# A fused 16-sequence two-layer transformer block: other constants, clock table and task order for the last two sequences

## The edit

Only what happens after tick 518 changes. `CLOCKS` gets other stretches; the last sequence's layer 1 attention gets 28 ticks in place of 27 and a key pass that follows the maxima by 18 steps in place of 13, with the constants that go with it; and within a tick the tasks of the `late` branches of all engines are permuted. No instruction of the arithmetic is added or removed.

What the clock tables unroll to (values of `g`, `h`, `k`; a dash is a pause). `k` has no work before 538, and `h` has none of its attention steps after 533 and no work at all after 541:

| before | after |
|---|---|
| g 518-520, h 518-520 | g 518-523, h 518-523 |
| g 521-522, h - | g 524-528, h - |
| g 523-524, h 521-522 | g 529-545, h 524-540 |
| g -, h 523-526 | (with k 524-540) |
| g 525-527, h 527-529 | g -, h 541-545, k 541-545 |
| g -, h 530-531 | k 548-553 alone |
| g 528-536, h - | k 554 on, h past its work |
| g 537, h 532, then h 533-548 | |
| k 535 on (work from 538), h past its work | |

```diff
-L1_TICKS = (28, 27)
+L1_TICKS = (28, 28)
-CLOCKS = (TICKS * NB + 6, (5, 3, 2), (2, 6, 0), (3, 5, 0), (9, 0, 11), (1, 17, 4))
+CLOCKS = (TICKS * NB + 6, (4, 4, 0), (2, 2, 0), (5, 0, 6), (17, 24, 30), (1, 35, 8))
-KEY_LAG = (14, 13)
-
-HEADS_AT = (8, 8)
-TURN_AT = (10, 9)
+KEY_LAG = (14, 18)
+
+HEADS_AT = (8, 10)
+TURN_AT = (10, 11)
-NA_LAG = (0, 1)
-VALUES_AT = (8, 7)
+NA_LAG = (0, 4)
+VALUES_AT = (8, 9)
```

One of the permuted late branches, that of the score banks' order; those of the projection banks, of POOL, ACT, DVE and PE are permuted in the same manner:

```diff
         if late(g) and r == 0:
+            second_keys(h, k, 0)
+            second_keys(h, k, 1)
+            second_tops(h, k, 0)
+            second_tops(h, k, 1)
             turned(g, 2, 1)
-            second_tops(h, k, 0)
             tops(g, 0, 0)
-            second_keys(h, k, 0)
-            second_tops(h, k, 1)
-            second_keys(h, k, 1)
```

More of the change, by code:

```diff
@@ L318, in pj_order @@
         if late(g) and r == 0:
+            second(h, k, 0)
             pairs("q", g, -1)
             values(h, k, 0)
+            second(h, k, 1)
+            values(h, k, 1)
             pairs("k", g, -1)
+            misc(g, h, k)
+        elif late(g) and r == 1:
             second(h, k, 0)
+            second(h, k, 1)
+            values(h, k, 0)
+            pairs("pv", g, 3)
+            values(h, k, 1)
+            misc(g, h, k)
+        elif late(g) and r == 2:
+            second(h, k, 0)
+            misc(g, h, k)
+            values(h, k, 0)
+            values(h, k, 1)
+            second(h, k, 1)
+            pairs("v", g, -1)
+        elif late(g) and r == 3:
+            second(h, k, 0)
+            values(h, k, 0)
             misc(g, h, k)
@@ L325, in pj_order @@
             second(h, k, 1)
[L326 to L345, removed]
         elif r == 0:
@@ L420, in score_order @@
             second_keys(h, k, 1)
+            second_tops(h, k, 0)
             second_tops(h, k, 1)
         elif late(g) and r == 2:
+            second_keys(h, k, 0)
+            second_tops(h, k, 0)
+            second_keys(h, k, 1)
+            tops(g, 0, 2)
+            second_tops(h, k, 1)
+        elif late(g) and r == 3:
             second_tops(h, k, 0)
@@ L426, in score_order @@
             second_keys(h, k, 1)
-            tops(g, 0, 2)
-        elif late(g) and r == 3:
             turned(g, 1, 0)
             tops(g, 0, 3)
[L431 to L434, removed]
         elif r == 0:
@@ L884, in tick @@
                 if late(g) and r == 0:
+                    small(g, h, k)
                     p, i = pair(g, 2)
@@ L887, in tick @@
                         scale_probs(i, p, 3)
-                    small(g, h, k)
                     p, i = pair(g, 1)
@@ L1102, in tick @@
                 if late(g) and r == 0:
-                    second_attention(h, k, 0)
                     p, i = pair(g, 2)
@@ L1109, in tick @@
                         exp0(i, p, 3)
-                    second_attention(h, k, 1)
+                    others(g, h, k)
+                    p, i = pair(g, 2)
+                    if i is not None:
+                        copy_turned(i, p, 3)
+                    p, i = pair(g, 0)
+                    if i is not None:
+                        exp0(i, p, 0)
+                    second_attention(h, k, 0)
                     p, i = pair(g, -1)
@@ L1113, in tick @@
                         copy_q(i, p)
[L1114 to L1120, removed]
+                    second_attention(h, k, 1)
                 elif late(g) and r == 1:
-                    second_attention(h, k, 0)
-                    others(g, h, k)
                     p, i = pair(g, 2)
@@ L1134, in tick @@
                 elif late(g) and r == 2:
+                    p, i = pair(g, 0)
+                    if i is not None:
+                        exp0(i, p, 1)
+                    p, i = pair(g, -1)
+                    if i is not None:
+                        values(i, p)
                     second_attention(h, k, 0)
@@ L1137, in tick @@
                     if i is not None:
-                        exp0(i, p, 1)
+                        exp0(i, p, 2)
                     others(g, h, k)
[L1140 to L1145, removed]
                     second_attention(h, k, 1)
@@ L1476, in tick @@
                 if late(g) and r == 0:
+                    norms(g)
                     p, i = pair(g, 1)
@@ L1499, in tick @@
                         invert_sums(i, p, 3)
+                    others(g, h, k)
                     norms(g)
                 elif late(g) and r == 2:
+                    p, i = pair(g, 0)
+                    if i is not None:
+                        invert_sums(i, p, 0)
+                    norms(g)
                     others(g, h, k)
+                    p, i = pair(g, 0)
+                    if i is not None:
+                        row_max0(i, p, 2)
                     second_attention(h, k, 0)
@@ L1506, in tick @@
                     if i is not None:
[L1507 to L1510, removed]
                         invert_sums(i, p, 1)
-                    p, i = pair(g, 0)
-                    if i is not None:
-                        row_max0(i, p, 2)
                 elif late(g) and r == 3:
-                    norms(g)
-                    others(g, h, k)
                     p, i = pair(g, 0)
@@ L1835, in tick @@
                 if late(g) and r == 0:
[L1836 to L1842, removed]
+                    second_keys(h, k, 0)
+                    second_turns(h, k, 0)
                     p, i = pair(g, -1)
@@ L1846, in tick @@
                     second_values(h, k, 0)
+                    second_keys(h, k, 1)
+                    second_turns(h, k, 1)
+                    second_values(h, k, 1)
+                    second_tops(h, k, 0)
+                    second_tops(h, k, 1)
+                    p, i = pair(g, 2)
+                    if i is not None:
+                        turn_probs(i, p, 1)
                     p, i = pair(g, -1)
@@ L1849, in tick @@
                         project_k(i, p)
+                    p, i = pair(g, 0)
+                    if i is not None:
+                        max_scores0(i, p, 0)
+                    others(g, h, k)
+                elif late(g) and r == 1:
+                    second_turns(h, k, 0)
                     second_keys(h, k, 0)
[L1851 to L1854, removed]
                     second_turns(h, k, 1)
-                    second_keys(h, k, 1)
-                elif late(g) and r == 1:
-                    second_tops(h, k, 0)
+                    second_values(h, k, 0)
                     p, i = pair(g, 3)
@@ L1861, in tick @@
                         pv0(i, p)
-                    second_turns(h, k, 0)
-                    second_keys(h, k, 0)
                     p, i = pair(g, 2)
@@ L1866, in tick @@
                         turn_probs(i, p, 2)
-                    second_values(h, k, 0)
                     second_keys(h, k, 1)
-                    second_turns(h, k, 1)
+                    second_tops(h, k, 0)
+                    second_values(h, k, 1)
                     second_tops(h, k, 1)
                     others(g, h, k)
-                    second_values(h, k, 1)
                 elif late(g) and r == 2:
-                    second_tops(h, k, 0)
                     second_turns(h, k, 0)
-                    second_tops(h, k, 1)
-                    second_turns(h, k, 1)
+                    others(g, h, k)
                     second_keys(h, k, 0)
                     second_values(h, k, 0)
+                    second_values(h, k, 1)
+                    second_tops(h, k, 0)
+                    second_turns(h, k, 1)
                     second_keys(h, k, 1)
+                    p, i = pair(g, -1)
+                    if i is not None:
+                        project_v(i, p)
                     p, i = pair(g, 0)
```

## The computation

```python
xn = _layernorm(x, axis=-1)
x = x + _L0_attn_ref(xn, ...) + _L0_ffn_ref(xn, ...)
xn = _layernorm(x, axis=-1)
x = x + _L1_attn_ref(xn, ...) + _L1_ffn_ref(xn, ...)
# L1 attention: two softmax maps of 8-wide heads, combined
o = o1 - lam * o2
ms = jnp.mean(jnp.square(o), axis=-1, keepdims=True)
o = o * jax.lax.rsqrt(ms + EPS) * ln_w + ln_b
```

## The kernel as it stood

| | |
|---|---|
| median of 3 runs | 2456.41 us (2455.2 to 2460.99) |
| profiled execution, its own time | 2456.76 us |
| its span in the trace | 2455.0 us |
| PE busy | 2290.9 us (93%) |
| DVE busy | 1845.9 us (75%) |
| ACT busy | 1844.6 us (75%) |
| POOL busy | 1451.4 us (59%) |
| chain that ended last | PE 68%, DVE 11%, ACT 10%, issue 5%, DMA 3% |

### One profiled run, no edit

How to read it: one execution, slowest core, us unless ns; L and a number is a source line. 1 busy time by engine, 2 the same in 40 slices (tenths; PEclk the granted TensorE clock), 3 DMA queues, 4 the chain that set the end, 5 groups by cost and what they waited for, 6 DMA issues and landing times.

```text
span 2455.0 us, 87807 instructions
## 1 busy us (share of the span) xinstructions
PE 2290.9 (93%) x35968; PEld 1201.2 (49%) x35968; DVE 1845.9 (75%) x5125; ACT 1844.6 (75%) x4195; POOL 1451.4 (59%) x1356
## 2 busy tenths in 40 slices
PE   7999999999999999999999999999999999999866
PEld 3555455455545545554454545545554554545321
DVE  5568697887878778787877868778787877868664
ACT  5877777877777787777877778787777877777534
POOL 6976474755657575574855647475574756647201
PEclk9999999999999999999999999999999999999867
DMA  3020020201102020020201002020020201002020
GB/s 103 3 58 3 7 58 7 54 7 33 32 7 58 7 54 7 13 52 7 58 3 45 20 7 58 7 54 7 20 46 7 58 3 46 19 3 58 2 57 5
DMA packets 59966, 70.81 MB, mean 29 GB/s; under 512 B 11056, under 2 KB 55344, under 8 KB 56368
## 3 DMA queue, kind: packets, MB, share of 16 engines
q1 hardware_dynamic: 59568, 65.21, 11.2%
HBM read 35.04 MB, written 29.36 MB: 26 GB/s over the span
## 4 chain that ended last, share of the span: by engine, by line
PE 68%; DVE 11%; ACT 10%; issue 5%; DMA 3%; POOL 1%; SPq 1%; ACTq 0%; POOLq 0%; DVEq 0%
PE pj L1599 18%; PE pj L1725 9%; PE sc L1663 9%; PE pj L1695 9%; DVE mx L1366 6%; PE pj L1619 5%; PE pj L1711 5%; PE sc L1680 5%; ACT pt L1049 4%; PE sc L1758 4%; PE sc L1772 4%; ACT pq L999 3%; PE pj L1589 2%; DVE pq L1313 1%; POOL pq L848 1%
## 5 line engine op out<-in xcount | busy, mean ns | idle before, releaser
L848 POOL TENSOR_SCALAR pq<-pq,rsum 128x128 f32<-128x128 f32 (+3 forms) x1024 | 1156.5, 1144 | 501.3 <-DVE rsum L1320 501.3
L1366 DVE TENSOR_REDUCE mx<-sc 128x2 f32<-128x1024 f32 x512 | 616.0, 1218 | 175.8 <-PE sc L1772 172.8
L1049 ACT ACTIVATE pt<-sc 128x1024 f32<-128x1024 f32 x512 | 513.2, 1026 | 166.8 <-PE sc L1758 161.9
L999 ACT ACTIVATE pq<-pq,mx 128x128 f32<-128x128 f32 (+3 forms) x1024 | 567.4, 564 | 17.3 <-DVE mx L1313 16.3
L1313 DVE CUSTOM_DVE_ANT_0 pq<-sc,relkey 128x128 f32<-128x128 f32 (+3 forms) x1024 | 450.4, 484 | 166.6 <-PE sc L1663 164.8
L1017 ACT ACTIVATE pt<-sc 128x384 f32<-128x384 f32 (+1 forms) x768 | 361.5, 530 | 75.8 <-PE sc L1680 74.7
L1663 PE MATMUL sc<-K,Q 64*128 64x128 f32 (+3 forms) x2048 | 361.5, 451 | 2.8 <-ACT pt L1017 0.8
L1695 PE MATMUL pj<-pt,v 128*32 128x128 f32 (+2 forms) x7168 | 305.8, 321 | 0.4
L1680 PEld LDWEIGHTS sc<-ident,pq 64*128 64x128 f32 x5120 | 209.7, 139 | 109.0 <-issue 63.1
L1599 PE MATMUL pj<-xnT,wqkv 128*32 128x512 f32 x2048 | 253.7, 610 | 4.6 <-ACT xnT L950 2.0
L1695 PEld LDWEIGHTS pj<-pt,v 128*32 128x32 f32 x7168 | 203.1, 110 | 79.1 <-issue 49.3
(11 more groups left out here) (117 smaller groups left out, 2932.0 us busy)
## 6 DMA issues: line engine op xcount, KB each, us to landing
scr_p<-y SPq DMA_DIRECT2D x160, 128.0 KB, 3.7
QS<-scr_p SPq DMA_DIRECT2D x30, 384.0 KB, 5.8
KS<-scr_p SPq DMA_DIRECT2D x30, 384.0 KB, 5.8
x_in<-in_L_attn_x SPq DMA_DIRECT2D x16, 256.0 KB, 2.9
scr_p<-tanh SPq DMA_DIRECT2D x32, 128.0 KB, 3.1
out_x<-xres SPq DMA_DIRECT2D x15, 256.0 KB, 2.3
QS<-nrow SPq DMA_DIRECT2D x180, 4.0 KB
wqkv<-in_L_attn_w_qkv SPq DMA_DIRECT2D x1, 1536.0 KB, 6.9
```

What stands on the lines that cost most here:

```text
L848: pool.tensor_scalar(rows, rows, rsum[:, row_slot(i, p), c:c + 1], None, ALU.mult).then_inc(s_scl, 1)
L999: act.activation(rows, rows, ACT.Exp, scale=-1.0, bias=mx0[:, row_slot(i, p), c:c + 1], accum_out=lsum[:, row_slot(i, p), c:c + 1]).then_i ...
L1049: act.activation(pt1[:, slot:slot + 2, :], sc_pairs[both // 2][:, :, :], ACT.Exp, scale=float(DS) ** -0.25).then_inc(s_exp1, 2)
L1366: dve.reduce_max(mx1[:, g % 2, n:n + 2 * NT + 1:2 * NT], sc_pairs[both // 2][:, :, :], AXIS.X).then_inc(s_mxd1, 2)
```

## A guess before measuring

PE was taken to bind the kernel almost to the end, but not where the change acts. 2456.4 us less 14.6 for the transfers plus 3 for the pause of `h` gave 2444.8, predicted as 2445 us, from 2432 to 2459.

## Measured

New time over old: 0.9974, so close to no change.

| | before | after |
|---|---|---|
| median of 8 runs | 2455.8 us (2453.36 to 2460.99) | 2449.37 us (2447.2 to 2451.43) |
| ratio | 1 | 0.9974, 95% interval 0.9965 to 0.9982 |
| span of the profiled execution | 2455.0 us | 2445.4 us |
| PE busy | 2290.9 us | 2289.5 us |

The kernel is 6.4 us faster: 0.26%, clear of the noise, and within 0.3%. The profiled execution after is one of the faster ones (its own time is 2447.2 us), so the two traces differ by 9.6 us and not by 6.4. One execution of the kernel before that was taken beside the experiments (3207.93 us, granted clock 0.65) and one of the kernel with the new late order to the end (2876.63 us, 0.75) are left out of every ratio.

The account below looks back on a forecast made before the run.

Parts of the forecast that it names:

- within 0.3%: Outcome class for the whole kernel: time within 0.3% of before, given a chance of 0.23.
- the handover: Last sequence passing from layer 0 to layer 1: scratch store and restacking loads, 14.6 us on the chain, nearly all expected to go.
- faster by over 0.3%: Outcome class for the whole kernel: faster than before by over 0.3%, given a chance of 0.64.
- The 14.6 us of store and restacking loads leave the path: Last sequence, layer 0 to 1: transfers of 2.37, 4.51 and 7.68 us nearly all leave the path, covered by attention.
- the ten ticks of attention that cover the transfers: The other sequence's attention, now beside the norm, projections, rotary embedding and transfers, expected to take nearly all 14.6 us off the path.
- The pause of `h` gives back 3 us.: Layer 0 output projection to transpose of normed rows, 23.4 us: half now runs with `h` paused, estimated to cost 3 us.
- The larger lag is about neutral: Last sequence's layer 1: five fewer steps sharing PE, five more with maxima alone at 1.23 us each, five more keys alone.
- granted clocks of 0.83 and 0.70: PE's clock between 2325 and 2375 us, where PE was read as busy only 33.6 of 50 us.
- The strongest way to the other side, 2463 us: Rival: the wait moves rather than goes, PE idles before the handover, and the lag adds reductions; slower had chance 0.13.
- The bare norm: Part of the 2463 us rival: the norm with nothing beside it leaves PE idle some 14 us before the handover.
- the lag's five reductions: Part of the 2463 us rival: the larger lag adds its five reductions, 6.2 us, at the end.

Follow-up runs that it names:

- the new late order to the end: Kernel after, with g advancing idly through ticks k 541 to 561, so the new late table orders the last sequence's layer 1: 2451.42 us, ratio 0.9983.

## Looking back

### Why the direction was right and the size was not

The prediction was 2445 us, 11.4 below the 2456.4 that it started from; the kernel took 2449.37, 6.4 below the 2455.8 measured beside it. The range of 2432 to 2459 held it, and the direction was right. Both are in part luck, since the time was won in a phase that the prediction called neutral, and not at the handover from which it took its gain. The likeliest outcome by its chances, faster by over 0.3%, just missed: the gain is 0.26%.

Terms used here: the common point is the start of the first of the last sequence's two layer-0 output projections, up to which the order of the work is alike. The first maximum is the start of that sequence's first layer-1 reduction (DVE L1366), the maxima phase runs from it to the end of the last such reduction, and the phase of keys alone from there to the end. The tail is what the sequence before the last still has to do once its attention steps are over: its last head groups, transposes and output projection. The pairing is how `g` and `h` advance together or pause up to `g` 536. The permuted order within a tick came with it in every run that had it.

**The main cause.** The time is won in the last 97 us, in the last sequence's layer 1 attention, and only by three parts of the change together: the longer lag, the tail beside the first maxima, and the pairing with the permuted order. Against before, the trace after has the maxima phase at 50.0 in place of 64.3 us and the phase of keys alone at 38.0 in place of 32.3. The longer lag alone moved 10.3 us out of the first and put 11.5 into the second, ratio 1.0002. The tail beside the first maxima alone gave 1.0002; both together on the old pairing 0.9992 (0.9983 to 1.0001), and 0.9995 (0.9986 to 1.0004) with the usual order behind the tail, as the change has it; pairing and tail at a lag of 13 gave 1.0000, and pairing and lag without the tail 1.0013. All three: 0.9974 (0.9965 to 0.9982). That the parts are needed together is shown by these times. Why the price of the lag fell from 11.5 to 5.7 us is shown only in part, as told under the clock.

**"The 14.6 us of store and restacking loads leave the path" (the term that was mis-sized).** They did leave it: no such transfer is in the chain after, and PE no longer waits for one. But the first maximum started at 88.1 in place of 89.3 us after the common point: 1.2 us, not 14.6, and that is no more than noise, as with the lag alone, on the old pairing, it came at 86.1. Two things were read wrongly. The length of a transfer on the chain was taken for idle time: from 2338.70 to 2357.64 us before, PE was busy 9.75 of 18.94 us, stood 5.36 us for the other sequence's last head norm and only 1.61 us for the transfers. And the ten ticks of attention that cover the transfers were not idle filler; before, they ran ahead of the handover, where PE was busy 20.1 of 25 us. From the transpose of the normed rows to the first maximum the kernel after takes 39.0 us in place of 31.3, and the other sequence's last output product started at 95.1 us from the common point in place of 81.2. From the common point to the first maximum PE was idle 19.9 us in place of 22.5. The step was right on where the wait goes and wrong in taking its length for the gain.

**"The pause of `h` gives back 3 us."** The price was put in the wrong place. The stretch from the output projection to the transpose of the normed rows fell by 12.3 us, from 23.4 to 11.1, since DVE did nothing else first; PE was busy 10.9 of the 11.1 us. Ahead of it, the output projection started 38.0 us after the common point in place of 34.7, so 3.3 us were given back there. Part of that is another cause: a DVE cast that takes 0.21 us took 3.14, beside a POOL memset that the new order had put there, with PE idle 3.70 us. Moved ahead, the memset left the cast at 0.21, and PE waited 0.87. But the projection still started at 37.6, with PE busy 2.6 us more at a lower granted clock (0.79 in place of 0.84), so how much of the 3.3 us is the memset's stays open; that kernel's ratio of 0.9965 (0.9952 to 0.9977) doesn't separate from the 0.9974 of the change.

**"The larger lag is about neutral."** True on the kernel before (1.0002). False as a term of this sum, as the other parts without it gave 1.0000. Three differences are in the traces. With a lag of 18 one value product stands between the maxima in place of two. DVE's timeline before, at the two products:

```profile
2398.91 2.36 DVE L1366 TENSOR_REDUCE mx<-sc 128x2 f32<-128x1024 f32 x2 [4.45 <-PE sc L1772]
...
2418.68 1.23 DVE L1366 TENSOR_REDUCE mx<-sc 128x2 f32<-128x1024 f32 x1 [5.07 <-PE sc L1772]
```

and after, at the one:

```profile
2400.94 1.23 DVE L1366 TENSOR_REDUCE mx<-sc 128x2 f32<-128x1024 f32 x1 [3.38 <-PE sc L1772]
```

DVE stands while PE does the product. Second, two head norms that stood ahead of reductions in DVE's order fall behind the last one. Third, the key pass no longer catches up with the transfer of the maxima, for which PE had waited 3.07 us, behind the last maximum, with new clocks and a lag of 13. The price is one more value product behind the last maximum: 5.7 us in the phase of keys alone with the whole change, 11.5 with the lag alone. Of the 5.8 us between the two, 4.0 are PE busy for longer at a lower granted clock (0.73 in place of 0.77), and 1.8 are idle time.

**What the sum left out: the clock.** The prediction named granted clocks of 0.83 and 0.70 and priced nothing by them. The feed-forward product of 128 matmuls took 3.70 us wherever the tail stood beside it and 5.37 to 6.30 where it didn't. This isn't more clock: over the maxima phase the granted clock was 0.67 with the change, 0.69 with the lag alone and 0.71 before. In the trace before, a stretch at the lower level, from 2368.7 to 2372 us, fell into the product; in the trace after, the product began when such a stretch had just ended. Why the stretches fall where they do isn't shown. The last three value products took 13.0 us after, 13.1 with the new late order to the end and 14.6 with the earlier memset, and 15.9 to 16.5 in all five runs with the lag but without one or both of the other two parts. The Trainium skill, "TensorE: Matmul & The Clock Gate", section "HAM oscillation — how this bites in real kernels", tells of a kernel in which PE's waits for DMA let the clock fall, so that the next burst of matmuls starts at the lower one. The trace before agrees at the handover: in the 5.36 us in which PE stood for a head norm the clock fell to the lower level, and the products that followed ran at a granted clock of 0.50, from 2348.5 to 2360 us. So does the run with tail and lag on the old pairing: PE stood 10.92 us for the transfers, and the clock was at 0.50 until 2358 us, 5 us after PE had started again. The length of the feed-forward product isn't explained by it: in that same run it took 3.70 us. For the last value products the cause of the higher clock isn't settled either: in that run the last one took 5.34 us in place of 3.64.

**The strongest way to the other side, 2463 us.** The bare norm didn't leave PE idle for 14 us, but for 0.2 of the 11.1 us from the projection to the transposes, and the lag's five reductions didn't add to the end. What came nearest is the change without the tail beside the first maxima, 2459.84 us: there the tail ran alone, and the first maximum started at 92.2 us.

**What stays open.** The shares of the three parts don't add up, so none has a size of its own. The pairing and the permuted order within a tick were never separated, so the third part may be either. The run with a lag of 13 kept four constants that belong to 18. The change's clocks on the old tables weren't tried. The order within a tick in the last phase may be worth up to 0.1%: 0.9983 (0.9973 to 0.9992) with the new late table in place of the usual one against 0.9974. The phases come from one trace for each kernel, and runs of one kernel differ by 4 to 10 us, 5 us of it already at the common point, so a difference of 2 us in one phase says nothing.

### What to carry to other kernels

When a wait is covered by other work, ask where that work stood before: the gain is the idle time that vanishes over both places, not the length of the wait. And before a transfer on the chain is counted as a wait, look at how busy the engine was meanwhile: here 9.75 of 18.94 us. In the tail of a pipeline in which every engine runs a fixed order, single edits can each be worth nothing (1.0002, 1.0002, 1.0000) and all of them together 0.26%, so test a lag, an overlap and a pairing together before dropping any. Price the products near the end at both levels of the clock: the same 128 matmuls took 3.7 us in some of these kernels and 5.4 to 6.3 in others.

### What the hardware showed

A DVE cast from float32 to bfloat16 in SBUF that takes 0.21 us took 3.14 beside a POOL memset of 3.51 us with another of 0.95 behind it, and ended at 2304.84 us, 0.07 after the second memset. With the memset moved ahead by one tick the same cast took 0.21 us. A larger cast (L1340) took 1.37 us beside a POOL tensor_tensor that ended at 2330.03, and 0.43 in the kernel before. A DVE reduction out of PSUM kept its 1.23 us beside the memset. The Trainium skill, "SBUF — State Buffer", section "Who interferes with whom", states that DVE in a two-port mode, which casts can enter, and GpSimd (POOL) contend for a shared port pair: whoever issues first has it for the whole instruction, and the other is fully blocked. The trace agrees on the blocking: the cast wasn't slowed in proportion but ended with the second memset, and not between the two. The mode of the cast isn't visible in it. The memset had no urgency; it came into the way only by its place in POOL's order, behind a head scale that waited for DVE.
